# Layer 0's second factors by one-hot matrix products with separate slots for DMA tiles, and one fused scan loop in layer 1

## The diff under test

In layer 0 the pairs are put into other tiles and another order. The 24 tiles whose two channels lie in different blocks of 32 take their second factor from PSUM: 16 different ones are made on TensorE, the first two as before and the others by `choose`, which does a single one-hot product on `stack`, where six DMAs (three of ScalarE's queue, three of SyncE's) have put the high and low parts of a block above one another. Each of the eight for block 1 serves two tiles. These tiles use three ring slots; the 13 other tiles are fetched by DMA as before, into four slots of their own. The repeated first factors are three instead of four. The constant for the one-hot matrices shrinks, is loaded earlier, and ScalarE expands it. In layer 1 one loop does both scans: `gram` makes both turns at once, the rows of directions 1 and 2 stay in PSUM, and directions 3 and 4 are added there by products with the identity. The gate's copies move into the state loop, and the row work moves out of the branch. The diff's core:

```diff
-OFF01 = [[(p // 4, Q + 4 * t + p % 4) for p in range(128)] for t in range(8)]
-OFF2 = [[(p // 2, 2 * Q + 2 * t + p % 2) for p in range(128)] for t in range(16)]
...
-PAIRS = [(OFF01[t], 0) for t in range(8)] + [(OFF2[t], 3) for t in range(16)] \
-    + [(DIAG[j][t], j) for j in range(3) for t in range(4)] + [(OPPOSITE, None)]
+def off_diagonal(first, second, t):
+    return [(Q * first + p // 4, Q * second + 4 * t + p % 4) for p in range(128)], first, (second, t)
+def pair_tiles():
+    diagonal = iter([(DIAG[j][t], j, None) for j in (0, 2, 1) for t in range(4)])
+    tiles = [off_diagonal(0, 2, 0), off_diagonal(0, 2, 1)]
+    for t in range(8):
+        tiles += [off_diagonal(0, 1, t), off_diagonal(2, 1, t), next(diagonal)]
+        tiles.append(off_diagonal(0, 2, t + 2) if t < 6 else next(diagonal))
+    return tiles + list(diagonal) + [(OPPOSITE, None, None)]
+PAIRS = pair_tiles()
...
 NRING = 7
-NSEL = 6
+CHOSEN = list(dict.fromkeys(source for _, _, source in PAIRS if source))
+NCHOSEN, DIRECT = len(CHOSEN), 2
+FIRST_USE = [min(n for n in range(NPAIR) if PAIRS[n][2] == c) for c in CHOSEN]
+LAST_USE = [max(n for n in range(NPAIR) if PAIRS[n][2] == c) for c in CHOSEN]
+BY_DMA = [n for n in range(NPAIR) if PAIRS[n][2] is None]
...
+def bank_of(s):
+    return s % 2 if s < 4 else (2, 0, 1)[(s - 4) % 3]
+MADE = [n for n in range(NPAIR) if PAIRS[n][2] is not None]
+SLOT = [3 + BY_DMA.index(n) % 4 if n in BY_DMA else MADE.index(n) % 3 for n in range(NPAIR)]
...
+def before_in_slot(n):
+    return max((m for m in range(n) if SLOT[m] == SLOT[n]), default=None)
...
+def before_in_bank(s):
+    return max((r for r in range(s) if bank_of(r) == bank_of(s)), default=None)
...
-REPS = (0, 3, 1, 2)
...
+NHOT = 1 + DIRECT + 1 + 8
+HOT_REP, HOT_ROWS = 1 + DIRECT, 2 + DIRECT
...
-PREPARE = 22
-SPREAD, PER = 11, 3
+PREPARE = 26
+PER = 9
...
-        T_c = [ring[:, 0:L], rows(5)]
+        T_cc = ring[:, 0:2 * L].rearrange("p (t l) -> p t l", t=2)
+        T_c = [ring[:, 0:L], ring[:, L:2 * L]]
...
-        GM = rows(17.5, 1).rearrange("p (i d l) -> p i d l", i=4, d=2)
+        GM = ring[:, 5 * L:7 * L].rearrange("p (i d t l) -> p i d t l", i=4, d=2, t=2)
...
+        def y_row(c):
+            o = c // 2 % 2 * HL + c % 2 * E
+            return (pa, pb)[c // 4][:, o:o + E]
...
+        gates = (pa[:, :], px[0:EB, :])
...
+        pool_sum, sel_psum = rows(24, 1, C), (pb, pc, pa)
...
-            def second_factors(tiles):
+            def low_parts():
+                sp.wait_ge(ev["split"], 2)
+                for j in range(3):
+                    sp.dma_start(stack[Q:2 * Q, j * L:(j + 1) * L].bitcast(F32), p_low[j * Q:(j + 1) * Q, :].bitcast(F32)).then_inc(ev["stack_in"], 16)
+            def second_factor(n):
                 sp.wait_ge(ev["pool_out"], 6 * 16)
-                for n in tiles:
-                    if n >= NRING:
-                        sp.wait_ge(ev["pair_mm"], n - NRING + 1)
-                    if n < 8:
-                        src = pool_rows(2 * Q + 4 * n, [0, Q], [L, 4])
-                    elif n < 24:
-                        src = pool_rows(4 * Q + 2 * (n - 8), [0, 2 * Q], [L, 2])
-                    elif n < NPAIR - 1:
-                        src = pool_rows(2 * Q * ((n - 24) // 4) + 4 * ((n - 24) % 4), [L, Q], [L, 4])
-                    else:
-                        src = pool_rows(Q // 2, [2 * Q * L, 3], [L, Q])
-                    sp.dma_start(slot(n, len(PAIRS[n][0])), src).then_inc(ev[f"ring{n % NRING}"], 16)
+                if before_in_slot(n) is not None:
+                    sp.wait_ge(ev["pair_mm"], before_in_slot(n) + 1)
+                if n < NPAIR - 1:
+                    c, d = PAIRS[n][0][0]
+                    src = pool_rows(2 * Q * (c // Q) + d - c, [L, Q], [L, 4])
+                else:
+                    src = pool_rows(Q // 2, [2 * Q * L, 3], [L, Q])
+                sp.dma_start(slot(n, len(PAIRS[n][0])), src).then_inc(ev[f"ring{SLOT[n] - 3}"], 16)
             load()
             sp.dma_start(KC["k_grp"][:, :], k["k_grp"][:, :]).then_inc(ev["setup_g"], 16)
+            sp.dma_start(KC["k_hot"], k["k_hot"][:, :]).then_inc(ev["setup_g"], 16)
             pair_weights(0)
-            sp.dma_start(KC["k_sel"], k["k_sel"][:, :]).then_inc(ev["sel_in"], 16)
             pair_weights(1)
+            low_parts()
+            spread()
+            second_factor(BY_DMA[0])
+            second_factor(BY_DMA[1])
             pair_weights(2)
-            spread()
-            second_factors(range(NSEL, NRING + 2))
+            second_factor(BY_DMA[2])
+            second_factor(BY_DMA[3])
             pair_weights(3)
-            second_factors(range(NRING + 2, SPREAD))
             others = [(W[n][:, :], w[n][:, :]) for n in W]
-            others += [(KC[n][:, :], k[n][:, :]) for n, _, _ in CONSTS if n not in ("k_grp", "k_sel")]
+            others += [(KC[n][:, :], k[n][:, :]) for n, _, _ in CONSTS if n not in ("k_grp", "k_hot")]
             for i in (2, 3):
                 others += [(bkv[i][:, :], w[f"b_kv{i}"].broadcast_to([128, 2 * C])),
                            (w1_in[:, (i - 2) * HID:(i - 1) * HID], w[f"w_1_{i}"][:, :]),
                            (z[0][:, (i - 2) * 3 * C:(i - 1) * 3 * C], w[f"w_2_{i}"][:, :])]
-            for t in range(SPREAD, NPAIR):
-                second_factors((t,))
-                at = PER * (t - SPREAD)
-                for dst, src in others[at:at + PER]:
+            for m, n in enumerate(BY_DMA[4:]):
+                for dst, src in others[PER * m:PER * (m + 1)]:
                     sp.dma_start(dst, src).then_inc(ev["setup_w"], 16)
+                second_factor(n)
             store()
...
+                def choose(q, block, out, last):
+                    for h, cs in halves:
+                        ins = mm(out[:, cs], one_hot[:, q * 128:(q + 1) * 128], stack[:, block * L + h * HL:block * L + (h + 1) * HL],
+                                 start=True, stop=True)
+                    ins.then_inc(ev[last], 1)
...
-                    select(len(REPS) + t, sel_psum[t], "sel_ps")
+                for t in range(DIRECT):
+                    select(1 + t, sel_psum[t], "sel_ps")
+                chosen_at = [max(LAST_USE[before_in_bank(s)] - 1 if before_in_bank(s) is not None else 1, 0) for s in range(NCHOSEN)]
...
-                    if 1 <= t < len(REPS):
-                        pe.wait_ge(ev["rep_sb"], t)
-                        select(t, pa, "rep_ps")
                     pe.wait_ge(ev["pair_pp"], t + 1)
-                    if t + 2 < NSEL:
-                        select(len(REPS) + t + 2, sel_psum[t % 2], "sel_ps")
+                    if t == 0:
+                        pe.wait_ge(ev["zeroed"], 3)
+                        pe.wait_ge(ev["stack_in"], 6 * 16)
+                    if t + 1 < len(REPS):
+                        pe.wait_ge(ev["rep_sb"], t + 1)
+                        choose(HOT_REP, REPS[t + 1], pa, "rep_ps")
+                    for s in range(DIRECT, NCHOSEN):
+                        if chosen_at[s] == t:
+                            r = before_in_bank(s)
+                            if r is None:
+                                pe.wait_ge(ev["rep_sb"], len(REPS))
+                            else:
+                                pe.wait_ge(ev["pair_pp"], LAST_USE[r] + 1)
+                            choose(HOT_ROWS + CHOSEN[s][1], CHOSEN[s][0], sel_psum[bank_of(s)], "sel_ps")
...
-                def gram(q):
-                    turn, c = 1 - q // NCH, q % NCH
-                    if q:
-                        pe.wait_ge(ev["w_gm"], q)
+                def gram(c):
+                    if c >= 2:
+                        pe.wait_ge(ev["w_gm"], c - 1)
                     for b in range(2):
-                        last = mm(pa[:, b * HL:b * HL + CH], chunk(T_bp[b], c), chunk(T_c[turn], c), start=True, stop=True)
+                        o = c % 2 * HL + b * 2 * CH
+                        last = mm(pc[:, o:o + 2 * CH], chunk(T_bp[b], c), T_cc[:, :, c * CH:(c + 1) * CH], start=True, stop=True)
                     last.then_inc(ev["w_g"], 1)
...
                 for c in range(NCH):
-                    gram(c + 1)
+                    if c + 1 < NCH:
+                        gram(c + 1)
+                    pe.wait_ge(ev["w_gm"], c + 1)
+                    g = GM[:, c % 4]
                     if c >= 4:
                         pe.wait_ge(ev["w_o"], c // 2 - 1)
-                    g, o = GM[:, c % 4, :, :], c // 2 % 2 * HL + c % 2 * CH
-                    for dst, e in ((pb[:, o:o + CH], slice(0, 128)), (pb[0:EB, o + 256:o + 256 + CH], slice(128, E))):
+                    elif c in (0, 2):
+                        pe.wait_ge(ev["z_sb"], (1, 3)[c // 2])
+                    o = c // 2 % 2 * HL + c % 2 * CH
+                    for dst, e in ((px[:, o:o + CH], slice(0, 128)), (px[0:EB, o + 256:o + 256 + CH], slice(128, E))):
                         for b in range(2):
```

(166 more changed lines are left out.)

53 lines of the change are left out of this document (30 added, 23 removed).

## The program it belongs to

```python
# layer 0: pooled group norm, then a quadratic form with a masked weight
p = avg_pool_3x3(gn(x))                         # (n, L, C), L = 1024, C = 96
wm = weight * mask                              # (O, C, C)
t = einsum('nlc,ocd->nlod', p, wm)
y = einsum('nlod,nld->nlo', t, p) + bias
x = x + y
# layer 1: selective scan in four directions (E = 192, N = 16)
b, c, dlt = projections of each direction
y_k = cumulative state sums (phi * cumsum(dlt * b * xs / phi)) times c, plus Ds
ys = y1 + y2 + y3 + y4                          # 1, 2 along rows; 3, 4 along columns
yn = layernorm over E of ys;  u = yn * z        # then convolutions, and layers 2 and 3
```

## Baseline

| | before |
|---|---|
| time, median of 3 runs | 305.0 us (303.95 to 306.38) |
| time of the profiled execution | 303.99 us |
| its span | 302.2 us |
| PE busy | 255.3 us (84%) |
| DVE busy | 183.3 us (61%) |
| ACT busy | 86.8 us (29%) |
| POOL busy | 48.9 us (16%) |
| DMA moved | 28.51 MB |
| mean granted clock of this core | 0.954 |

### Profiler output for the unedited kernel

The page is one execution under the profiler, slowest core; times in us unless marked ns, Lnnn a source line. Parts: engine busy times, 40 slices in busy tenths (PEclk is TensorE's granted clock), DMA queues, the critical chain, the costliest instruction groups (busy, mean ns, idle before and its releaser), DMA issues.

```text
span 302.2 us, 2875 instructions; the slowest of 8 cores (298.8 to 302.2 us)
## 1 busy us (share of the span) xinstructions
PE 255.3 (84%) x1006; PEld 132.5 (44%) x1006; DVE 183.3 (61%) x377; ACT 86.8 (29%) x179; POOL 48.9 (16%) x26
## 2 busy tenths in 40 slices
PE   1969995856499939999999999999699989978972
PEld 1445531212133303434556458888354426634730
DVE  3689528643379932579497432227629865679663
ACT  1141200000200000088486351233266632235202
POOL 2236409200000010236200000000302900000000
PEclk9979997999979987999999999999999999998977
DMA  6994899999989810000000000000000000000000
GB/s 129 270 351 157 284 286 301 308 259 244 243 291 277 277 46 2 0 0 0 0 3 0 1 0 2 2 0 1 8 0 2 1 0 0 0 2 0 0 1 26
DMA packets 10694, 28.51 MB, mean 94 GB/s; under 512 B 1963, under 2 KB 4243, under 8 KB 10675
## 3 DMA queue, kind: packets, MB, share of 16 engines
q1 hardware_dynamic: 10675, 28.28, 32.6%
HBM read 27.29 MB, written 0.98 MB: 94 GB/s over the span
## 4 chain that ended last, share of the span: by engine, by line
PE 56%; DMA 12%; DVE 12%; SPq 9%; ACT 5%; issue 3%; POOL 2%; DVEq 0%; ACTq 0%; POOLq 0%
PE px L492 12%; DMA ring<-pool_dram 9%; SPq L438 6%; PE px L524 3%; DMA arena<-k_sel_dram 3%; PE px L588 3%; PE pa L635 3%; PE pb L653 3%; PE pb L620 2%; SPq L415 2%; PE pc L583 2%; POOL arena L1697 2%; DVE pb L1261 1%; PE pb L654 1%; PE pc L600 1%
## 5 line engine op out<-in xcount | busy, mean ns | idle before, releaser
L492 PE MATMUL px<-ring,wsym 128*96 128x512 f32 (+1 forms) x148 | 71.6, 634 | 20.0 <-DVE ring L1239 14.6
L1239 DVE TENSOR_TENSOR ring<-rep,ring 128x1024 f32<-128x1024 f32 x30 | 41.8, 1410 | 24.6 <-DMA ring<-pool_dram 24.3
L492 PEld LDWEIGHTS px<-ring,wsym 128*96 128x96 f32 (+1 forms) x148 | 24.5, 172 | 64.8 <-issue 32.9
L1335 DVE TENSOR_TENSOR arena<-pa,k_tri 128x256 f32<-128x256 f32 x16 | 6.7, 421 | 18.3 <-PE pa L635 18.3
L1261 DVE SCALAR_TENSOR_TENSOR pa<-arena,cols,pa 128x1024 f32<-128x1024 f32 x12 | 15.5, 1290 | 0.4
L898 ACT ACTIVATE arena<-k_two,cols 128x128 f32<-128x128 f32 x6 | 1.9, 388 | 43.3 <-DMA arena<-w_dram 43.3
L1665 POOL TENSOR_TENSOR arena<-arena 128x1152 f32<-128x1152 f32 (+2 forms) x4 | 9.3, 2328 | 29.6 <-DMA arena<-pair_mt_dram 29.6
L1691 POOL MEMSET arena<- 128x3468 f32 x1 | 3.0, 2987 | 67.9 <-DVE stats L1359 67.9
L524 PE MATMUL px<-arena,ring 128*128 128x512 f32 x32 | 13.9, 592 | 0.0
L588 PE MATMUL px<-w_dt,arena 128*128 128x384 f32 x32 | 13.1, 490 | 0.0
L448 PE MATMUL pc<-idle 128*128 128x512 bf16 x45 | 13.0, 436 | 0.0
(11 more groups left out here) (285 smaller groups left out, 475.5 us busy)
## 6 DMA issues: line engine op xcount, KB each, us to landing
ring<-pool_dram SPq DMA_DIRECT2D x30, 512.0 KB, 11.8
wsym<-pair_w_dram SPq DMA_DIRECT2D x2, 576.0 KB, 9.8
arena<-pair_m_dram SPq DMA_DIRECT2D x2, 576.0 KB, 11.3
arena<-pair_wt_dram SPq DMA_DIRECT2D x2, 576.0 KB, 12.8
arena<-pair_mt_dram SPq DMA_DIRECT2D x2, 576.0 KB, 14.2
pool_dram<-pooled SPq DMA_DIRECT2D x6, 128.0 KB, 6.3
arena<-k_sel_dram SPq DMA_DIRECT2D x1, 480.0 KB, 10.2
x<-x_dram SPq DMA_DIRECT2D x2, 192.0 KB, 3.3
```

The costliest lines, as they stand in the source:

```text
L492: return mm(px[0:C, h * HL:(h + 1) * HL], wsym[0:n, t * C:(t + 1) * C], slot(t, n)[:, h * HL:(h + 1) * HL], start=(t == 0), stop=(t == NPA ...
L1239: v.tensor_tensor(slot(n), row(rep, PAIRS[n][1]), second, mul).then_inc(ev["pair_pp"], 1)
```

## A guess before measuring

DMA supply was taken as layer 0's limit, with TensorE to become it. From 305 us, layer 0's -16.5 (-15 + 1 - 2.5) and layer 1's -1.5 (-2.5 + 1) gave 287 us, range 279 to 294.

## Measured

Faster: a run takes 3.7% less time than it did.

The changed kernel takes 293.23 us in the median of 4 runs (292.09 to 293.82), the kernel before 305.0 us on the same chip (303.95 to 306.38); the ratio is 0.9626 with a 95% interval of 0.9584 to 0.9668. The profiled execution's span on its slowest core is 290.3 us, against 302.2 us before.

The account below looks back on a forecast made before the run.

Parts of the forecast that it names:

- DMA supply was the limit: Layer 0: TensorE idles 20.0 us, mostly behind VectorE's factor products, which wait 24.3 us for DMA tiles; about 9 MB less helps.
- TensorE's spare time would take over: Layer 0: TensorE makes the tiles no longer fetched; 1.41 us per tile stays below its 1.94 us, so TensorE becomes the limit.
- 16.5 us to layer 0: Layer 0's total gain: -15 idle time, +1 one-hot passes, -2.5 ScalarE's wait for the constant.
- 1.5 us to layer 1: Layer 1's total gain: -2.5 from fewer hand-overs and the moved branch exit, less 1 for gate copies.
- TensorE's idle time before its pair products: Layer 0: 20.0 us shrink to 5, about 1 for the stack's copies and about 4 at the end: -15 us.
- the last tile's load: End of layer 0: waits for its slot, lands in half of 10.84 us or less in an empty queue, costing about 4.
- The earlier one-hot constant: Start of layer 0: ScalarE's wait for it until 14.26 us, which delays pooling's scale, goes: -2.5 us.
- One loop in layer 1: Fused scan loop: same products, fewer hand-overs and the exit hidden give -2.5, less 1 for gate copies: -1.5 us.
- The 2.46 us of exit: Layer 1: the branch's exit, 2.46 us of issue time in the chain, moves behind other work; part of the -2.5 us.
- The gate's copies: Layer 1's term: moving these copies into the state loop costs 1 us.
- the one-hot passes: Layer 0, TensorE: 44 passes 0.23 us apart cost 10.1 us against 9.2 us for the 40 before: +1 us.
- The rival: DMA latency stays 10.84 us; first product held about 9 us, last tiles about 9 more: 305 us; within 1% given 0.03.

## Afterwards

### Why the prediction was right in direction and too hopeful in size

**The main cause of the 11.8 us is that layer 0 hardly waits any more for tiles from the DMA queue: 19.4 MB instead of 28.5 MB pass, and 24 of 37 tiles take a second factor that TensorE made.** VectorE's waits for such tiles fell from 24.3 to 1.6 us, and layer 0 ends 11.1 us earlier at the median core (107.1 against 118.2 us). With layer 0's edits kept and layer 1 as in the old kernel, the time is as good (ratio 0.967 against 0.963, with intervals that overlap). Cutting the old kernel's tile loads to half, in the same number and order, made layer 0 end 8.1 us (by columns) and 8.6 us (by rows) earlier at the median core, though the kernel's time, which the slowest core sets, fell by 1.8 and 1.3% only. Putting the 9.4 MB back into the changed kernel, with no tile depending on them, gave more than all of it back: 309.9 us, ratio 1.016. In that run SyncE also stood 17.8 us behind its own extra loads, so its size is not that of the volume alone. That DMA supply was the limit and TensorE's spare time would take over was right. How much is due to the fewer bytes, and how much to the fetched tiles being spread over the order with slots of their own, no run parts.

The forecast was 287 us, and 293.2 us were measured. The forecast gave 16.5 us to layer 0 and 1.5 us to layer 1; the runs show 11.1 us and nothing. That the total came within 6 us of the forecast is partly luck, since errors of both signs met. The steps that were off:

- **TensorE's idle time before its pair products, forecast to shrink by 15 us, shrank by 11.6 us on the profiled core (20.0 to 8.4 us) and by 8.9 us in the mean of the eight (17.4 to 8.5 us).** The 20.0 us were the most of any core. The mis-sized term is the last tile's load, which was to land in half of 10.84 us or less once the queue was empty and to cost about 4 us. It took 8.64 us in an empty queue, and TensorE's wait for it even grew, from 5.4 to 8.4 us. Not the queue but its form made it slow: its outermost step has length 3, and the engines stood mostly at one or two tenths. Issued as three loads of 32 rows, it lands in 2.6 us and the kernel falls to a ratio of 0.950. The Trainium skill, page "DMA: Bandwidth & Descriptors", section "Why a DMA increments its semaphore by 16 and not by 1", says that a DMA uses the largest number of engines up to 16 that divides the slowest dimension of both its patterns. By that rule the last load (3 and 96) gets 3 engines, and the trace agrees, with 60 to 89 GB/s in most of this stretch against about 300 GB/s where the profile shows the engines full.
- **The earlier one-hot constant was to bring 2.5 us, and the start became slower:** the first pair product begins at 24.8 us instead of 22.6 us in the mean of eight cores. The forecast was read from the one core that started latest. ScalarE's wait for the constant did go. But the pair weights landed earlier too, and GpSimd's product on them now ran beside VectorE's work: on the profiled core two subtractions that split off the pooled values' low parts took 2.86 us instead of 1.30 us. With GpSimd's product held back they take 1.30 us and TensorE's first one-hot product begins at 16.71 us instead of 18.30 us, and yet the end stays: TensorE then waits 2.51 us for the copies that put high and low parts above one another, and the six passes behind that pause run at a granted clock of 0.50. The Trainium skill, page "SBUF — State Buffer", section "SBUF: two separate sides", says that a VectorE operation with two SBUF inputs and a GpSimd operation that reads SBUF exclude each other for a whole instruction. The trace agrees: of the twelve pair products with both inputs in SBUF ten take 1.21 to 1.23 us, as those with one input in PSUM do, and the two that begin while GpSimd works take 3.14 and 2.35 us.
- **One loop in layer 1 was to bring 1.5 us, and brought none:** 38.4 us from scan to the next stage in both kernels. The 2.46 us of exit that the forecast wanted to hide were VectorE's, between its row statistics, and they did leave the chain. TensorE's own exit came into it, 1.4 to 1.7 us, with six idle products (nothing uses their results) of 1.47 us behind it, and the row statistics lost the second loop as their cover, which was left out of the sum. So the first transposes behind the scan end 36.1 us after its start instead of 34.0 us: 1.2 us of these 2.1 us stay when TensorE's exit is put behind the transposes, and are the statistics'; the other 0.9 us are exit and idle products. What the chain won behind the transposes is as much, 2.1 us. Putting the exit behind the transposes is no remedy: the stretch then takes 41.5 us, 3.1 us more, of which a part is the clock, at half behind that pause. The gate's copies, forecast to cost 1 us in the state loop, cost nothing: from layer 0 to the scan the kernels take 58.45 and 58.25 us. On two of eight cores the granted clock fell to 0.78 behind the scan and cost another 1.8 us.
- **Not in the sum at all** was the time of the pair products themselves, which went the helpful way: 68.1 us busy against 71.6 us on the profiled core, 68.4 against 73.4 us in the mean. With fewer pauses before it TensorE's granted clock stayed at 0.97 to 1.00 up to the last wait, where it was 0.88 to 0.98. This closes the balance of layer 0 in the mean of the eight cores: -8.9 us idle, -5.1 us products, +2.2 us at the start and a remainder of 0.5 us (1 us was forecast for the one-hot passes) put the end of layer 0 11.3 us earlier.

The rival, that a load still takes 10.84 us from issue to landing and eats all of the gain, had the right symptom for one load and the wrong reason. The other twelve landed in 8.3 us in the median, and VectorE waited 1.6 us for them.

### What to carry to other kernels

When a stage is fed by a saturated DMA queue and another engine has gaps, let that engine make the operands, and interleave so that the few tiles still fetched are spread and have slots of their own (this kernel does so; no run measured it by itself); then look at the very last load, which nothing covers. Look at the outermost length of each load's pattern before sizing its landing. And when two loops are fused, list what the second loop covered: it has to run somewhere else. Before a forecast is built on one core's trace, look whether that core is like the others.

### What the runs showed of the hardware that was not expected

- A load of 384 KB with an outermost step of length 3 took 8.64 us with the queue to itself; the same bytes as three loads of 32 rows took 2.6 us each, side by side.
- Halving the bytes of 30 loads but not their packets brought their landing only from 11.8 to 8.9 us in the median; halving both, by loading 64 of 128 rows, only to 10.6 us.
- After the wait for the last tile TensorE's twelve products ran at 0.63 us each (7.58 us) instead of 0.43 us, and took 6.8 to 8.2 us on the eight cores. With a pause of 3.2 us instead of 8.4 us they took 8.27 us on the profiled core and 5.4 to 8.3 us on the eight, so on most cores the shorter pause did not spare the clock.
- Leaving a branch cost TensorE 1.4 to 1.7 us of issue time in the changed kernel and 2.9 to 3.4 us with the exit behind the transposes, and behind the longer pause the granted clock stood at half on six of eight cores in the same 3 us. Why the second is longer no run shows.
